# First experts of a routed layer: the product order of the up projection turned around, its weights loaded for each tile

**Profiler page.** How to read it: one execution, slowest core, us unless ns; L and a number is a source line. 1 busy time by engine, 2 the same in 40 slices (tenths; PEclk the granted TensorE clock), 3 DMA queues, 4 the chain that set the end, 5 groups by cost and what they waited for, 6 DMA issues and landing times.

```text
span 1200.4 us, 22734 instructions
## 1 busy us (share of the span) xinstructions
PE 1015.3 (85%) x8200; PEld 434.4 (36%) x8233; DVE 911.6 (76%) x1434; ACT 783.1 (65%) x1563; POOL 205.2 (17%) x207
## 2 busy tenths in 40 slices
PE   6599989999999999999999984559999384868990
PEld 3222222222222222222222224426666262735660
DVE  5899979999999999999999968525565588553334
ACT  2259979999999999999999982224444463431333
POOL 7210000000000000000000000722222240073662
PEclk9679989999999999999999996579999696978995
DMA  3498970000000000000000008511111210012423
GB/s 117 142 231 205 159 100 14 2 14 14 15 1 15 14 15 2 14 14 15 1 15 1 1 1 264 159 33 39 33 36 30 72 38 0 1 40 51 125 77 105
DMA packets 76833, 66.85 MB, mean 56 GB/s; under 512 B 9386, under 2 KB 66111, under 8 KB 76743
## 3 DMA queue, kind: packets, MB, share of 16 engines
q1 hardware_dynamic: 70647, 53.91, 18.6%
q0 software_dynamic: 6096, 11.71, 3.4%
HBM read 34.93 MB, written 33.04 MB: 57 GB/s over the span
## 4 chain that ended last, share of the span: by engine, by line
PE 61%; ACT 11%; DVE 11%; issue 8%; POOL 4%; DMA 3%; SPq 1%; DVEq 0%; POOLq 0%; ACTq 0%
PE PVp L745 20%; PE ST L734 18%; ACT E L1131 9%; PE SM L872 6%; POOL xslots L586 3%; PE SM L1045 3%; PE SM L692 2%; DVE mx L1450 2%; PE ST L1055 2%; PE ST L719 2%; PE PVp L889 1%; DVE U L1691 1%; DVE XS L1531 1%; PE ST L925 1%; PE ST L710 1%
## 5 line engine op out<-in xcount | busy, mean ns | idle before, releaser
L1450 DVE TENSOR_REDUCE mx<-SM 128x1 f32<-128x1024 f32 x512 | 592.2, 1218 | 45.8 <-PE SM L692 45.8
L1131 ACT ACTIVATE E<-ST 128x512 f32<-128x512 f32 x1024 | 552.9, 600 | 57.8 <-PE ST L734 46.0
L692 PE MATMUL SM<-KG,QG 64*128 64x512 bf16 x1024 | 333.0, 393 | 10.7 <-DMA KG<-krows 4.3
L734 PE MATMUL ST<-Q,KG 64*128 64x512 bf16 x1024 | 325.8, 386 | 6.0 <-ACT E L1131 5.2
L745 PE MATMUL PVp<-E,Vw 128*32 128x256 f32 x4096 | 322.8, 393 | 0.4 <-ACT E L1131 0.4
L586 POOL DMA_INDIRECT xslots<-XI,idx x64 | 63.5, 993 | 762.5 <-DVE idx L1603 743.8
L745 PEld LDWEIGHTS PVp<-E,Vw 128*32 128x32 f32 x4096 | 84.6, 108 | 190.8 <-ACT E L1131 173.7
L734 PEld LDWEIGHTS ST<-Q,KG 64*128 64x128 bf16 x1024 | 67.9, 93 | 233.7 <-ACT E L1131 197.4
L692 PEld LDWEIGHTS SM<-KG,QG 64*128 64x128 bf16 x1024 | 65.4, 94 | 43.0 <-DVE mx L1450 37.8
L1687 DVE TENSOR_TENSOR A<-SM,B 128x512 f32<-128x512 f32 x39 | 27.0, 692 | 70.9 <-PE SM L872 70.9
L1237 ACT ACTIVATE A<-A 128x512 f32<-128x512 f32 x39 | 24.6, 631 | 77.4 <-DVE A L1687 77.4
(11 more groups left out here) (311 smaller groups left out, 1056.1 us busy)
## 6 DMA issues: line engine op xcount, KB each, us to landing
xslots<-XS SPq DMA_DIRECT2D x4, 2064.0 KB, 34.6
xslots<-XS SPq DMA_DIRECT2D x1, 3096.0 KB, 13.2
QG<-qrows SPq DMA_DIRECT2D x64, 48.0 KB
KG<-krows SPq DMA_DIRECT2D x64, 48.0 KB
XE<-xslots SPq DMA_DIRECT2D x39, 64.5 KB, 1.8
VF<-xslots SPq DMA_DIRECT2D x16, 129.0 KB
orows<-XS POOLq DMA_DIRECT2D x4, 512.0 KB, 9.1
W1A<-in_W1a SPq DMA_DIRECT2D x8, 256.0 KB, 7.0
```

The lines of the kernel that those rows point to most:

```text
L692: ins = pe.matmul(SM[n % 2][:, C * h:C * (h + 1)], QG[g % GB][r, P * qt:P * (qt + 1)], KG[g % GB][r, aa % 2, C * h:C * (h + 1)], start=Tru ...
L734: pe.matmul(bank[:], KG[g % GB][r, aa % 2, P * k:P * (k + 1)], Q2[p % 2][r, :], start=True, stop=True).then_inc(st_ready, 1)
L1131: act.activation(E[s % NE][:, aa, :], ST[n % 3][:], ACT.Exp).then_inc(st_taken, 1)
L1450: dve.reduce_max(mx[p % 2][:, m // 4, aa:aa + 1], SM[n % 2][:], AX).then_inc(sm_taken, 1)
```

**Old kernel.**

| | before |
|---|---|
| median of 3 runs | 1200.64 us (1200.2 to 1202.72) |
| profiled execution, its own time | 1202.22 us |
| its span in the trace | 1200.4 us |
| TensorE busy over the span | 1015.3 us (85%) |
| VectorE busy | 911.6 us (76%) |
| ScalarE busy | 783.1 us (65%) |
| GpSimd busy | 205.2 us (17%) |
| granted TensorE clock, mean | 0.912 |

**Computes.**

```python
xn = x * jax.lax.rsqrt(jnp.mean(x * x, axis=-1, keepdims=True) + eps) * ln_w   # 2048 tokens x 128
logits = xn @ Wg + bg
vals, idx = jax.lax.top_k(logits, 2)
topk_w = jax.nn.softmax(vals, axis=-1)
...
def step(acc, params):
    W1a_e, b1a_e, W1b_e, b1b_e, W2_e, b2_e, w_e = params
    a = xf @ W1a_e + b1a_e          # 128 -> 512
    b = xf @ W1b_e + b1b_e          # 128 -> 512
    y = jax.nn.silu(a) * b @ W2_e + b2_e   # 512 -> 128
    return (acc + w_e[:, None] * y, None)
```

**Change tried.** Five things change in the stage. The up weights become the stationary operand and the rows of the tile stream, so the products come out with the inner units on partitions, in four blocks of 128 units; the gated tile then has the layout that the down products want, and its turn on TensorE and its copy on ScalarE are gone. The biases are one column for each block and are read as a broadcast from a small table (`VC`). The up weights of a tile's expert are loaded for that tile into one of four buffers (two loads of 256 KB), where all eight experts' were resident; the broadcast biases are no longer loaded. The down products of tile t-1 follow directly on the up products of tile t. The loops of TensorE, VectorE and ScalarE are written out. VectorE's second bias sum of a tile waits until the down products have read what the buffer held two tiles earlier. The results that are gathered afterwards (`YG0`) get memory of their own.

```diff
--- before.py
+++ after.py
@@ -84,9 +84,6 @@
 T0 = (2 * N + E0 * (P - 1)) // P
 XB = 4
 R0 = E0 * N // P
-PEEL = 2
-PASSES = (T0 - PEEL - 1) // 4
-assert T0 == PEEL + 4 * PASSES + 1
 E1, F1 = 16, 176
 FT = F1 // 2
 CAP = 320
@@ -238,18 +235,15 @@
             return second.enter_context(nc.sbuf_tensor(name, shape, dt))
 
         WET = TMP[0:E0, :]
-        W1A = sc("W1A", [P, E0, F0])
-        W1B = sc("W1B", [P, E0, F0])
+        W1 = sc("W1", [P, XB, 2, F0])
         W2 = sc("W2", [P, E0, 4, P])
-        B1 = sc("B1", [P, E0, 2, F0])
         XE0 = sc("XE0", [P, XB, RW])
         XT0 = sc("XT0", [P, 2, P])
         A0 = sc("A0", [P, 2, F0])
         U0 = sc("U0", [P, 2, F0])
         SA0, G0 = A0, U0
-        GT0 = sc("GT0", [P, 2, 4, P])
         YE0 = sc("YE0", [P, XB, P])
-        YG0 = W1A[:].rearrange("p e f -> p (e f)").rearrange("p (t k d) -> p t k d", k=2, d=P)
+        YG0 = sc("YG0", [P, NT, 2, P])
         oid0 = sc("oid0", [P, XB], I32)
 
 
@@ -323,12 +317,12 @@
     w0_loaded = sem("w0_loaded")
     tot_ready, pos0_ready, tiles_ready = sem("tot_ready"), sem("pos0_ready"), sem("tiles_ready")
     s0_loaded = [sem(f"s0_loaded{b}") for b in range(XB)]
+    w1t_loaded = [sem(f"w1t_loaded{b}") for b in range(XB)]
     y0_scattered = [sem(f"y0_scattered{b}") for b in range(XB)]
     yg0_loaded = [sem(f"yg0_loaded{c}") for c in range(NC)]
     xe0_ready, xt0_taken, ab0_ready, sum0_ready, ab0_taken = (sem(n) for n in (
         "xe0_ready", "xt0_taken", "ab0_ready", "sum0_ready", "ab0_taken"))
-    silu0_done, g0_done, gt0_ready, gt0_taken = (sem(n) for n in (
-        "silu0_done", "g0_done", "gt0_ready", "gt0_taken"))
+    silu0_done, g0_done = sem("silu0_done"), sem("g0_done")
     y0_ready, y0_taken = sem("y0_ready"), sem("y0_taken")
 
 
@@ -466,12 +460,13 @@
 
 
         for e in range(E0):
-            sp.dma_start(W1A[:, e, :], a["W1a"][e]).then_inc(w0_loaded, 16)
-            sp.dma_start(W1B[:, e, :], a["W1b"][e]).then_inc(w0_loaded, 16)
-            sp.dma_start(B1[:, e, 0, :], a["b1a"][e].partition_broadcast(P)).then_inc(w0_loaded, 16)
-            sp.dma_start(B1[:, e, 1, :], a["b1b"][e].partition_broadcast(P)).then_inc(w0_loaded, 16)
             sp.dma_start(W2[:, e, :, :], a["W2"][e].rearrange("(f p) d -> p f d", p=P)).then_inc(w0_loaded, 16)
 
+
+        def load_weights0(b, t):
+            e = sp.value_load(tile_e[0:1, bass.ds(t, 1)], min_val=0, max_val=E0 - 1)
+            for y, n in enumerate(("W1a", "W1b")):
+                sp.dma_start(W1[:, b, y, :], a[n][bass.ds(e, 1)].rearrange("e d f -> (e d) f")).then_inc(w1t_loaded[b], 16)
 
         def load_tile0(b, t):
             s = sp.value_load(tile_s[0:1, bass.ds(t, 1)], min_val=0, max_val=R0 + T0 - 1)
@@ -479,6 +474,8 @@
                          .rearrange("t p w -> (t p) w")).then_inc(s0_loaded[b], 16)
 
         sp.wait_ge(tiles_ready, 1)
+        for b in range(XB):
+            load_weights0(b, b)
         sp.wait_ge(scattered, 16 * 2 * NT)
         for b in range(XB):
             load_tile0(b, b)
@@ -487,9 +484,11 @@
 
                 sp.wait_ge(g0_done, i * XB + (b + 1))
                 load_tile0(b, i * XB + (XB + b))
+                load_weights0(b, i * XB + (XB + b))
         for t in range(T0 - T0 % XB, T0):
             sp.wait_ge(g0_done, t - XB + 1)
             load_tile0(t % XB, t)
+            load_weights0(t % XB, t)
 
         def load_rows(dst, src, signal):
             for c in range(NC):
@@ -863,57 +862,38 @@
             pe.wait_ge(xt0_taken, t)
             pe.transpose(BK[6][:, 0:P], XE0[:, b, 0:P], ident[:]).then_inc(xe0_ready, 1)
 
-        def up0(h, t, free):
-            e = pe.value_load(tile_e[0:1, bass.ds(t, 1)], min_val=0, max_val=E0 - 1)
+        def up0(h, t):
+            pe.wait_ge(w1t_loaded[t % XB], 32 * (t // XB + 1))
             pe.wait_ge(xt0_taken, t + 1)
-            if free is not None:
-                pe.wait_ge(ab0_taken, free)
-            for y, w in ((0, W1A), (1, W1B)):
-                ins = pe.matmul(BK[2 * h + y], XT0[:, h, :], w[:, bass.ds(e, 1), :].rearrange("p e f -> p (e f)"),
-                                start=True, stop=True)
-            ins.then_inc(ab0_ready, 1)
-
-        def turn_g0(h, t, free):
+            if t >= 2:
+                pe.wait_ge(ab0_taken, t - 1)
+            for y in range(2):
+                for f in range(4):
+                    ins = pe.matmul(BK[2 * h + y][:, P * f:P * (f + 1)], W1[:, t % XB, y, P * f:P * (f + 1)],
+                                    XT0[:, h, :], start=True, stop=True)
+                ins.then_inc(ab0_ready, 1)
+
+        def down0(h, t):
+            e = pe.value_load(tile_e[0:1, t:t + 1], min_val=0, max_val=E0 - 1)
             pe.wait_ge(g0_done, t + 1)
-            if free is not None:
-                pe.wait_ge(gt0_taken, free)
+            pe.wait_ge(y0_taken, t + 1)
             for f in range(4):
-                ins = pe.transpose(BK[4][:, P * f:P * (f + 1)], G0[:, h, P * f:P * (f + 1)], ident[:])
-            ins.then_inc(gt0_ready, 1)
-
-        def down0(h, t, free):
-            e = pe.value_load(tile_e[0:1, bass.ds(t, 1)], min_val=0, max_val=E0 - 1)
-            pe.wait_ge(gt0_taken, t + 1)
-            pe.wait_ge(y0_taken, free)
-            for f in range(4):
-                ins = pe.matmul(BK[7][:, 0:P], GT0[:, h, f, :], W2[:, bass.ds(e, 1), f, :].rearrange("p e d -> p (e d)"),
+                ins = pe.matmul(BK[7][:, 0:P], G0[:, h, P * f:P * (f + 1)], W2[:, bass.ds(e, 1), f, :].rearrange("p e d -> p (e d)"),
                                 start=(f == 0), stop=(f == 3))
             ins.then_inc(y0_ready, 1)
 
         pe.wait_ge(mo_taken, 2 * NC)
         pe.wait_ge(tw_taken, 4)
-        pe.wait_ge(w0_loaded, 16 * 5 * E0)
+        pe.wait_ge(w0_loaded, 16 * E0)
         pe.wait_ge(s0_loaded[0], 16)
         pe.transpose(BK[6][:, 0:P], XE0[:, 0, 0:P], ident[:]).then_inc(xe0_ready, 1)
-        for t in range(PEEL):
-            turn_x0(t + 1, 1, t + 1)
-            up0(t % 2, t, None)
-            if t >= 1:
-                turn_g0((t - 1) % 2, t - 1, None)
-        with pe.Fori(0, PASSES) as i:
-            for u in range(4):
-                t, h = i * 4 + (PEEL + u), (PEEL + u) % 2
-                turn_x0((PEEL + u + 1) % XB, i + (1 + (PEEL + u + 1) // XB), i * 4 + (PEEL + u + 1))
-                up0(h, t, i * 4 + (PEEL + u - 1))
-                turn_g0(1 - h, i * 4 + (PEEL + u - 1), i * 4 + (PEEL + u - 1))
-                down0(h, i * 4 + (PEEL + u - 2), i * 4 + (PEEL + u - 1))
-        t = T0 - 1
-        up0(t % 2, t, t - 1)
-        turn_g0((t - 1) % 2, t - 1, t - 1)
-        down0(t % 2, t - 2, t - 1)
-        turn_g0(t % 2, t, t)
-        down0((t - 1) % 2, t - 1, t)
-        down0(t % 2, t, t + 1)
+        for t in range(T0):
+            if t + 1 < T0:
+                turn_x0((t + 1) % XB, (t + 1) // XB + 1, t + 1)
+            up0(t % 2, t)
+            if t:
+                down0((t - 1) % 2, t - 1)
+        down0((T0 - 1) % 2, T0 - 1)
 
 
         def conv(c):
@@ -1236,10 +1216,6 @@
             act.wait_ge(sum0_ready, t + 1)
             act.activation(SA0[:, h, :], A0[:, h, :], ACT.Silu).then_inc(silu0_done, 1)
 
-        def take_g0(h, t):
-            act.wait_ge(gt0_ready, t + 1)
-            act.copy(GT0[:, h, :, :].rearrange("p f t -> p (f t)"), BK[4]).then_inc(gt0_taken, 1)
-
         def take_y0(b, uses, t):
 
             act.wait_ge(y0_ready, t + 1)
@@ -1248,25 +1224,13 @@
 
         act.sem_inc(y0_taken, 1)
         take_x0(0, 0)
-        for t in range(PEEL):
-            take_x0((t + 1) % 2, t + 1)
+        for t in range(T0):
+            if t + 1 < T0:
+                take_x0((t + 1) % 2, t + 1)
             silu0(t % 2, t)
-            if t >= 1:
-                take_g0((t - 1) % 2, t - 1)
-        with act.Fori(0, PASSES) as i:
-            for u in range(4):
-                h, b = (PEEL + u) % 2, (PEEL + u - 2) % XB
-                take_x0(1 - h, i * 4 + (PEEL + u + 1))
-                silu0(h, i * 4 + (PEEL + u))
-                take_g0(1 - h, i * 4 + (PEEL + u - 1))
-                take_y0(b, i if PEEL + u - 2 < XB else i + 1, i * 4 + (PEEL + u - 2))
-        t = T0 - 1
-        silu0(t % 2, t)
-        take_g0((t - 1) % 2, t - 1)
-        take_y0((t - 2) % XB, (t - 2) // XB, t - 2)
-        take_g0(t % 2, t)
-        take_y0((t - 1) % XB, (t - 1) // XB, t - 1)
-        take_y0(t % XB, t // XB, t)
+            if t:
+                take_y0((t - 1) % XB, (t - 1) // XB, t - 1)
+        take_y0((T0 - 1) % XB, (T0 - 1) // XB, T0 - 1)
 
         act.wait_ge(in_mix, 16 * 8)
         def first_norm(c):
@@ -1681,15 +1645,22 @@
             add_chunk(X, X, NC + c, c, 4 + c)
 
 
-        def gate0(h, b, uses, t, free):
-            e = dve.value_load(tile_e[0:1, bass.ds(t, 1)], min_val=0, max_val=E0 - 1)
-            dve.wait_ge(ab0_ready, t + 1)
-            dve.tensor_tensor(A0[:, h, :], BK[2 * h], B1[:, bass.ds(e, 1), 0, :].rearrange("p e f -> p (e f)"),
```

(33 more changed lines are left out.)

**After the run.** Change in run time: -1.6%.

| | before | after |
|---|---|---|
| median time of 4 runs | 1201.68 us | 1182.0 us |
| profiled execution, its span | 1200.4 us | 1178.3 us |
| first up product to copy of the last down products | 794.1 to 935.5, 141.4 us | 786.3 to 910.5, 124.2 us |
| TensorE busy, all | 1015.3 us | 1001.4 us |
| ScalarE busy, all | 783.1 us | 769.4 us |

The changed kernel is faster: the ratio is 0.9836, with a 95% interval of 0.9814 to 0.9859, which is 19.7 us of the medians. The prediction said 1183 us: 18.5 us less in the stage of the first experts and 1 us more for the longer straight code.

A forecast was written before the change was run, and what follows sets the result against it. TensorE was taken to bound the first experts' stage: 39 x 0.45 = 17.5 us go, about 1 us at its end, and longer code adds 1 us. 1200.6 - 18.5 + 1 = 1183 us, range 1174 to 1198 us.

The forecast's parts named there:

- the longer straight code: Written-out loops of the changed kernel: fetching the longer code may cost a little, counted as 1 us more.
- That TensorE bounds the stage before: Stage of the first experts, kernel before: TensorE sets the pace, four tiles in 13.96 us, 3.49 us each.
- The turn costs 0.44 us a tile: Between up and down products of a tile, the turn of the gated tile takes 0.44 us, which the change removes.
- The up products as sixteen passes cost 1.94 us, and a tile 3.04 us: TensorE in the changed stage: sixteen passes 1.94 us, down products 0.97, turn of next rows 0.13, together 3.04 us a tile.
- A circle of VectorE at 2.9 us: Bias sum waits for the preceding down product: 1.53 us VectorE, 0.97 down products, some 0.4 signals, just below TensorE's 3.04 us.
- The loop's cost: TensorE's loop in the first experts' stage: 0.18 us a tile with the turn of the next rows, some 0.13 us kept.
- The loads: Per-tile loads in the stage: 512 KB weights and 129 KB rows in 3.04 us, 216 GB/s, against over 360 GB/s seen.
- The sum: Whole kernel: 1200.6 - 18.5 + 1 = 1183 us, with 3.04 us a tile on TensorE.
- the stage's ends: End of the first experts' stage: about 1 us goes, as the last turn and its copy fall away.
- The rival that I named: Four buffers, freed after 4.9 us, loads needing 10 us: 3.7 us per tile, 8 us more, 1209 us; chance of slower 0.12.
- The 8 MB that no longer load ahead of the stage: Ahead of the first experts' stage: these loads lie beside a chain that GpSimd paces; nothing counted for them.

**Why the prediction was right in time, and where its steps failed.**

The main cause: the changed kernel gained some 20 us because TensorE, which set the pace of the first experts, has less to do and to wait for in each of 39 tiles; a tile went from 3.51 to 3.14 us in the mean and the stage from 141.4 to 124.2 us. Two parts of the change were measured by themselves. With only the loops of TensorE, VectorE and ScalarE written out, the kernel before took 1189.38 us against 1197.61 us, 8.2 us less. With only the turn of the gated tile and its copy put back as work, the changed kernel took 1181.94 us against 1173.97 us, 8.0 us more. The third part, shorter up products, is 1.98 - 1.79 = 0.19 us a tile in the chains and was not run alone. With the loads out of the stage the three add up: 6.7 us for the loops in the stage, 39 x 0.44 = 17 us for the turn and 39 x 0.19 = 7 us for the up products make 31 us, an estimate, and with all up weights resident the stage fell by 29.9 us. The changed kernel gets only 17 to 18 us of them, because a third engine took over the pace: SyncE, which issues the loads.

**That TensorE bounds the stage before, right.** It was busy for 130.6 of 141 us in the stage, and the blocks of work in its chain, 1.98 + 0.44 + 0.89 + 0.11 = 3.42 us, fill all but 0.07 us of a tile of 3.49 us.

**The turn costs 0.44 us a tile, right in size.** Put back, it is 0.44 us in every tile of the chain. It does not come back in full in the time, 8.0 us and not 17, since the changed kernel waits for SyncE in part of that time.

**The up products as sixteen passes cost 1.94 us, and a tile 3.04 us: too much.** I took 0.97 us for eight passes of the down products from the span of their weight loads, which counts the last one in full, though the next passes overlap it; the chain had 0.89 us for the same eight passes. Sixteen passes measured 1.79 us, 0.112 us each, and a tile 1.79 + 0.89 + 0.11 = 2.79 us. The Trainium skill, "TensorE: Matmul & The Clock Gate", LDWEIGHTS, says that a weight load takes its columns divided by 1.2 in ns; for 128 columns that is an estimate of 107 ns, and the 112 ns from one pass to the next, each with new weights, lie close to it. The row of one such load lasts 192 ns in the trace, so by its duration alone it does not agree.

**A circle of VectorE at 2.9 us, wrong.** I said that a bias sum waits for the down products just ahead of it. It waits for those of the tile two before, and they run ahead of the up products that the sum reads, so they are long done. With all up weights resident a tile took 2.79 us in the chain, below that supposed bound, and VectorE's second sum waited for up products only (8.4 us in all).

**The loop's cost, too small.** I left 0.18 us a tile for the turn of the next rows and the loop together, kept 0.13 us of it, and so counted about 0.05 us a tile or 2 us for the loops. Written out alone they gave 8.2 us: 0.5 us at the edge of each pass, and 0.1 to 0.2 us in every pair of tiles inside a pass. The trace before had shown it: TensorE was idle ahead of its up products at 17 tiles, 7.2 us in all, and no longer so with the loops written out. The 1 us that I added for fetching longer straight code is not seen by itself; it is part of this net gain at most.

**The loads: checked for bytes, not for their issue. This is the step that failed.** I compared 216 GB/s with over 360 GB/s and found room, which is true: with half the bytes a load the stage took 122.2 us, hardly less than 123.0 and 124.2 us. But each tile now needs three issues with two values read into registers, and SyncE takes 2.91 us for them, with single issues in the stage of up to 1.6 us, and 3.15 us in the mean of 35 tiles. TensorE's 2.79 us is less than that, so SyncE sets the 3.14 us of a tile. With the same bytes and one of the three issues moved to ScalarE, the kernel took 1165.7 us, against 1197.61 us of the kernel before on the same chip, and its stage 112.3 us; with the weights resident, and results that belong to other experts, 1166.42 us and 111.5 us. The per-tile loads therefore take back about 12 us of the 30 us that the change gives in the stage without them (141.4 to 111.5 us).

**The sum, right by luck: two errors cancel.** 3.04 us a tile were said and 3.14 us measured, where TensorE's part was 0.25 us too dear and SyncE's 0.35 us were missing. In the traces the stage's part is 141.4 - 124.2 = 17.2 us against 18.5 us said: 39 x (3.51 - 3.14) = 14.4 us in the tiles and 2.8 us at the stage's ends, where 17.5 and 1 us were said. The rival that I named, late landing of the weights through too few buffers, had the right place but the wrong cause: rows did come late, 9.6 us of waiting at TensorE's matmuls, yet because they were issued late: SyncE waited for a free buffer only once. That rival assumed 4.9 us from a tile's first up product to its gating and 10 us for its loads to land. In the changed kernel a tile was gated 3.5 us after its up products began (900.16 to 903.67 us) and its rows landed 2.4 us after their issue, 3.9 us at most; with one weight load issued by ScalarE, where the trace has their landings too, the weights landed in a median of 2.8 to 3.0 us, 6.2 us at most. More buffers were not tried.

**The 8 MB that no longer load ahead of the stage, right to count nothing.** From GpSimd's first scatter to the first up product it took 794.1 - 746.8 = 47.3 us before and 786.3 - 740.2 = 46.1 us after; written out alone, with all loads in place, 47.2 us.

What stays open: in the traces the kernel before spends 1059.0 us outside the stage and the changed one 1054.1 and 1051.0 us. The trace of before has a wait of 4.3 us for loads of keys early in the attention stage, which the others lack or have at 1 us and less. With only the loops written out, a kernel that is the same outside the stage lacks the wait and spends 1053.0 us there, so that wait is not in every execution of that code. There is only one trace of the kernel before itself. By the medians 2 to 5 us of the gain lie outside the stage, and about 1 us of them is the stretch ahead of it. That no experiment told apart.

**What to carry to other kernels.**

When loads move into a loop, count the issuing engine as one more engine of the pipeline: its instructions for one step (registers read, issues, and their gaps) against the step's time, apart from the bytes. The trace before has the price: SyncE waited 81.0 us at 35 tiles, 2.3 us of each 3.5 us, so one rows' load took about 1.2 us of its time, and three such loads would be up to 3.5 us, by this estimate, more than TensorE's tile. Measured, they took 2.91 us without a slow issue and 3.15 us in the mean. Look then for an engine with idle time and give it a share of the issues; here one of three was worth 10.7 us in the stage.

**What the runs showed of the hardware.**

A load with a register in its address cost SyncE 0.34 to 0.38 us to issue, and the value read into the register another 0.27 us plus 0.15 us of register work, though the same issue took 1.2 to 2.0 us for five of 39 tiles (the one of 2.0 us ahead of the stage); with half the bytes three still took 1.0 to 1.4 us, and with one load moved to ScalarE none of the weight issues took over 0.40 us. What makes them slow was not tried. A pass of a float32 product with 128 columns and weights of its own took 0.112 us at a granted clock of 1.00, the upper of the two levels (2.4 GHz), and a pass of 512 columns 1.98 / 4 = 0.495 us, so sixteen short passes with new weights each were cheaper than four long ones.
